# Expert choice between a Mamba stage and an expert stage: limits summed ahead into a second bank, ranks without masks, tables loaded during the search, first one-hot table in 128 operations

**Profile.** The page is one execution under the profiler, slowest core; times in us unless marked ns, Lnnn a source line. Parts: engine busy times, 40 slices in busy tenths (PEclk is TensorE's granted clock), DMA queues, the critical chain, the costliest instruction groups (busy, mean ns, idle before and its releaser), DMA issues. The chain is left out here.

```text
span 4932.0 us, 78342 instructions
## 1 busy us (share of the span) xinstructions
PE 4398.5 (89%) x24781; PEld 2639.9 (54%) x24781; DVE 3934.9 (80%) x5062; ACT 3381.2 (69%) x5220; POOL 3804.5 (77%) x1388
## 2 busy tenths in 40 slices
PE   7999999999999999999999999999961899999990
PEld 3555555555555555555555555555531566666660
DVE  4999999999999999999999999999967543334325
ACT  4888888888888888888888888888853222222225
POOL 2888888888888888888888888888830577777753
PEclk9999999999999999999999999999975999999995
DMA  1111112111111111111111121111111233333327
GB/s 60 61 53 53 61 53 70 63 61 53 61 53 61 53 61 62 64 59 61 53 53 61 53 70 62 61 53 61 53 50 37 54 72 72 73 73 73 73 52 276
DMA packets 148746, 321.35 MB, mean 65 GB/s; under 512 B 35236, under 2 KB 110052, under 8 KB 127508
## 3 DMA queue, kind: packets, MB, share of 16 engines
q1 hardware_dynamic: 115092, 265.29, 16.1%
q0 software_dynamic: 28672, 34.69, 4.4%
q10 hardware_dynamic: 4608, 16.78, 0.8%
HBM read 245.24 MB, written 71.47 MB: 64 GB/s over the span
## 5 line engine op out<-in xcount | busy, mean ns | idle before, releaser
L924 POOL TENSOR_TENSOR sb_h<-sb_dtu,sb_b_row 128x2048 f32<-128x2048 f32 x512 | 2313.5, 4543 | 292.5 <-PE hT_ps L424 211.0
L788 DVE TENSOR_TENSOR_SCAN sb_h<-da_ps,sb_state,sb_h 128x512 f32<-128x512 f32 x1536 | 1888.2, 1268 | 97.9 <-ACT da_ps L645 90.9
L645 ACT ACTIVATE da_ps<-sb_dt,sb_a_neg 128x512 f32<-128x512 f32 x2050 | 1401.3, 690 | 276.1 <-DVE sb_h L788 264.4
L424 PEld LDWEIGHTS hT_ps<-sb_ident,sb_h 128*128 128x128 f32 x8208 | 923.6, 141 | 1026.3 <-issue 578.5
L424 PE MATMUL hT_ps<-sb_ident,sb_h 128*128 128x128 f32 x8208 | 1215.4, 280 | 141.6 <-ACT sb_chT L655 107.5
L655 ACT ACTIVATE sb_chT<-hT_ps,sb_cT 128x512 f32<-128x512 f32 x1026 | 700.5, 683 | 279.0 <-PE hT_ps L424 278.7
L804 DVE SCALAR_TENSOR_TENSOR sb_yT<-hT_ps,sb_cT,sb_yT 128x512 f32<-128x512 f32 x1026 | 754.0, 735 | 54.0 <-PE hT_ps L424 44.8
L788 DVE TENSOR_TENSOR_SCAN sb_h<-da_ps,sb_h 128x512 f32<-128x512 f32 x512 | 603.1, 1210 | 68.8 <-ACT da_ps L645 55.6
L434 PE MATMUL sum_ps<-sb_chT,sb_ident 64*64 64x512 f32 x4104 | 562.8, 617 | 52.1 <-ACT sb_chT L655 47.1
L358 PE MATMUL f_ps<-sb_u,sb_conv_d 128*128 128x512 f32 x1088 | 536.8, 594 | 1.6 <-ACT sb_uc L588 1.6
L1612 POOL DMA_INDIRECT rows_x<-sb_give,sb_idx x128 | 417.5, 3262 | 72.2 <-issue 41.9
(11 more groups left out here) (204 smaller groups left out, 5222.0 us busy)
## 6 DMA issues: line engine op xcount, KB each, us to landing
sb_b_row<-b_rows SPq DMA_DIRECT2D x130, 1024.0 KB, 4.7
sb_w<-in_W SPq DMA_DIRECT2D x32, 1024.0 KB, 6.9
sb_xT<-in_xT SPq DMA_DIRECT2D x34, 512.0 KB, 3.6
rows_table<-sb_row SPq DMA_DIRECT2D x33, 514.0 KB
sb_xk<-in_x SPq DMA_DIRECT2D x33, 512.0 KB, 5.1
rows_x<-sb_row SPq DMA_DIRECT2D x33, 512.0 KB
sb_x_f<-rows_x SPq DMA_DIRECT2D x32, 512.0 KB, 4.7
out<-sb_out_f ACTq DMA_DIRECT2D x32, 512.0 KB, 4.8
```

The source lines that it names most:

```text
L424: t = pe.transpose(hT_ps[:, 0 if q in ON_ACT else 1, m * P:(m + 1) * P], h[:, slot, m, q * P:(q + 1) * P], ident[:])
L645: act.activation(da_ps[:, m % 2, :], dt[:, slot, m, :], ACT.Exp, scale=a_neg[:, m, n:n + 1]).then_inc(decayed.sem, 1)
L788: dve.tensor_tensor_scan(h[:, n % 4, m, :], da_ps[:, m % 2, :], h[:, n % 4, m, :], before, ALU.mult, ALU.add).then_inc(scanned.sem, 1)
L924: pool.tensor_tensor(h[:, n % 4], dtu[:, slot], b_row[:, n // GN % 2, n % GN, :].unsqueeze(1).to_broadcast([P, M, CH]), ALU.mult).then_inc ...
```

**Old kernel.**

| what | us |
|---|---|
| measured time, median of 3 | 4933.1 (4932.68 to 4933.36) |
| profiled execution: time, span | 4933.96, 4932.0 |
| search rounds, first count to last total (3679.74 to 3766.22) | 86.5 |
| one round (3690.38 to 3695.67) | 5.29 |
| ScalarE in that round: 2048 columns, start to read-out | 1.91 |
| ScalarE in that round: 1280 columns, start to read-out; end | 1.25; 3693.81 |
| eight row scalings of 256 f32 columns, first expert | 2.19 |
| split, 2048 columns of 32 bits, start to next start (3792.85 to 3793.99) | 1.14 |
| operation that makes `taken`, 2048 columns | 2.28 |
| fc1 of the first expert starts; one fc1 on TensorE | 3848.87; 27.63 |
| one-hot table of the second expert starts | 3857.96 |

**Task.**

```python
x = layernorm(x + mamba(x))
xn = rmsnorm(x) * norm_weight
logits = xn @ router_weight.T + router_bias          # 16384 tokens x 16 experts
probs = softmax(logits, axis=-1)
_, idx = top_k(logits.T, 1024)                       # per expert
h = gelu(einsum('ecd,efd->ecf', xn[idx], fc1_weight) + fc1_bias)
y = einsum('ecf,edf->ecd', h, fc2_weight) + fc2_bias
gates = take_along_axis(probs.T, idx, axis=1)
output = scatter_add(idx, y * gates) / scatter_add(idx, gates)   # where a token was taken
x = layernorm(x + output)
```

**Modification.** The limits' matmul of round r+1 is issued after the sign sums of round r, into the other of two PSUM banks. VectorE counts 576 instead of 768 columns for the second candidate, ScalarE 1472 instead of 1280. The ranks of the tied entries are put behind all entries above the threshold, so that ranks beyond the capacity get a high part over 8, which no one-hot row matches; the two maskings and one sum go, and the shares get one more comparison. Six small tables are loaded in the search's block. The first expert's low one-hot table is made by 128 comparisons of 128 columns with a per-partition scalar, from a copied f32 table; later experts' as before.

```diff
-            SPL = 3 * TJ // 8
+            SPL = 9 * TJ // 32
...
+                    for dst, src in ((iota_lo, "iota_lo"), (iota_hi, "iota_hi"), (block_no, "block_no"),
+                                     (part_no, "part_no"), (nw_k, "nw_col"),
+                                     (fold, "fold")):
+                        sp.dma_start(dst[:], d[src]).then_inc(ex_in, 16)
...
-                        n = done(dve.tensor_scalar(passed[:, 0:3], cnt_ps[:, 0:3], 0.0, 0.0, ALU.is_ge, ALU.add,
+                        n = done(dve.tensor_scalar(passed[:, 0:3], cnt_ps[:, r % 2, 0:3], 0.0, 0.0, ALU.is_ge, ALU.add,
                                                    accum_out=passes[:]))
...
-                    dve.tensor_copy(before_n[:], cnt_ps[:, 2:4])
-                    dve.tensor_scalar(need[:], cnt_ps[:, 0:1], -1.0, float(K), ALU.mult, ALU.add).then_inc(cut_ops, 1)
+                    dve.tensor_copy(before_n[:], cnt_ps[:, 0, 2:4])
+                    dve.tensor_copy(n_all_above[:], cnt_ps[:, 0, 0:1]).then_inc(cut_ops, 1)
                     dve.wait_ge(cut_ops, 1)
                     ones = one[:].to_broadcast([P, TJ])
-                    dve.tensor_tensor_scan(n_above[:], ones, above[:], before_n[:, 0:1], ALU.mult, ALU.add)
-                    dve.tensor_tensor_scan(n_tied[:], ones, tied[:], before_n[:, 1:2], ALU.mult,
-                                           ALU.add).then_inc(cut_ops, 1)
+                    dve.tensor_tensor_scan(n_above[:], ones, above[:], before_n[:, 0:1], ALU.mult, ALU.add).then_inc(cut_ops, 1)
+                    dve.tensor_tensor_scan(n_tied[:], ones, tied[:], before_n[:, 1:2], ALU.mult, ALU.add).then_inc(cut_ops, 1)
                     dve.wait_ge(cut_ops, 2)
-                    dve.scalar_tensor_tensor(tied[:], n_tied[:], need[:], tied[:], ALU.is_le, ALU.mult)
-
-                    dve.scalar_tensor_tensor(n_above[:], n_tied[:], need[:], n_above[:], ALU.min,
-                                             ALU.add).then_inc(cut_ops, 1)
+                    dve.tensor_tensor(above[:], above[:], n_above[:], ALU.mult).then_inc(cut_ops, 1)
                     dve.wait_ge(cut_ops, 3)
-                    dve.tensor_tensor(above[:], above[:], tied[:], ALU.add).then_inc(cut_ops, 1)
-                    dve.wait_ge(cut_ops, 4)
-                    dve.tensor_tensor(above[:], above[:], n_above[:], ALU.mult).then_inc(cut_ops, 1)
+                    dve.scalar_tensor_tensor(tied[:], n_tied[:], n_all_above[:], tied[:], ALU.add, ALU.mult).then_inc(cut_ops, 1)
                     dve.wait_ge(cut_ops, 5)
-                    dve.tensor_scalar(slot_i[:], above[:], float(P - 1), None, ALU.add).then_inc(cut_ops, 1)
+                    dve.scalar_tensor_tensor(slot_i[:], above[:], float(P - 1), tied[:], ALU.add, ALU.add).then_inc(cut_ops, 1)
...
+                    def begin(r):
+                        pe.matmul(cnt_ps[:, r % 2, 0:3], same[:], limits[:], start=True, stop=False, skip_group_check=True)
+
+                    begin(0)
                     for r in range(ROUNDS):
                         pe.wait_ge(counted, r + 1)
-                        pe.matmul(cnt_ps[:, 0:3], same[:], limits[:], start=True, stop=False, skip_group_check=True)
-                        pe.matmul(cnt_ps[:, 0:3], twice[:], at_least[:], start=False, stop=False, skip_group_check=True)
+                        pe.matmul(cnt_ps[:, r % 2, 0:3], twice[:], at_least[:], start=False, stop=False,
+                                  skip_group_check=True)
                         pe.wait_ge(signed, r + 1)
-                        pe.matmul(cnt_ps[:, 0:3], same[:], sign_sums[:], start=False, stop=True,
+                        pe.matmul(cnt_ps[:, r % 2, 0:3], same[:], sign_sums[:], start=False, stop=True,
                                   skip_group_check=True).then_inc(totalled, 1)
+                        if r + 1 < ROUNDS:
+                            begin(r + 1)
...
-                for dst, src in ((iota_lo, "iota_lo"), (iota_hi, "iota_hi"), (block_no, "block_no"),
-                                 (part_no, "part_no"), (nw_k, "nw_col"),
-                                 (fold, "fold")):
-                    sp.dma_start(dst[:], d[src]).then_inc(ex_in, 16)
...
+                    if not e.per and not e.base:
+                        dve.tensor_copy(first_lo[:], lo).then_inc(first_lo_made, 1)
                     dve.tensor_tensor(hot_hi[:], hi.unsqueeze(1).to_broadcast([P, KT, NB, J]),
                                       iota_hi[:].unsqueeze(2).to_broadcast([P, KT, NB, J]),
                                       ALU.is_equal).then_inc(hots, 1)
-                    dve.tensor_tensor(hot_lo[:], lo.unsqueeze(3).to_broadcast([P, NB, J, P]),
-                                      iota_lo[:].unsqueeze(1).unsqueeze(1).to_broadcast([P, NB, J, P]),
-                                      ALU.is_equal).then_inc(hots, 1)
+                    if e.per or e.base:
+                        dve.tensor_tensor(hot_lo[:], lo.unsqueeze(3).to_broadcast([P, NB, J, P]),
+                                          iota_lo[:].unsqueeze(1).unsqueeze(1).to_broadcast([P, NB, J, P]),
+                                          ALU.is_equal).then_inc(hots, 1)
+                    else:
+                        dve.wait_ge(first_lo_made, 1)
+                        for b in range(NB):
+                            for j in range(J):
+                                op = dve.tensor_scalar(hot_lo[:, b, j, :], iota_lo[:], first_lo[:, b, j:j + 1], None,
+                                                       ALU.is_equal)
+                        op.then_inc(hots, 1)
...
-                    dve.scalar_tensor_tensor(taken[:], chosen, 0.0, odds[:], ALU.is_gt, ALU.mult).then_inc(share_ops, 1)
+                    dve.scalar_tensor_tensor(taken[:], chosen, 0.0, odds[:], ALU.is_gt, ALU.mult).then_inc(in_list, 1)
+                    dve.wait_ge(in_list, 1)
+                    dve.scalar_tensor_tensor(taken[:], chosen, float(KT), taken[:], ALU.is_le, ALU.mult).then_inc(share_ops, 1)
```

More of the change, by code:

```diff
@@ L1010, in sem @@
             return ctx.enter_context(nc.semaphore(name))
+        iota_lo = sb("iota_lo", [P, P], BF16)
+        iota_hi = sb("iota_hi", [P, KT, J], BF16)
+        block_no = sb("block_no", [P, NB, J], BF16)
+        part_no = sb("part_no", [P, 1])
+        nw_k = sb("nw_k", [P, KD])
+        fold = sb("fold", [P, 2 * KT])
+        ex_in, in_list = sem("ex_in"), sem("in_list")
+        NC2 = 6
         slot_lo = sb("slot_lo", [P, NB, P], BF16)
@@ L1055, in experts_phase @@
             before_n = sb2("before_n", [P, 2])
-            need = sb2("need", [P, 1])
-            cnt_ps = ctx2.enter_context(nc.psum_tensor("cnt_ps", [P, CH], F32))
+            n_all_above = sb2("n_all_above", [P, 1])
+            cnt_ps = ctx2.enter_context(nc.psum_tensor("cnt_ps", [P, 2, CH], F32))
             cut_ps = ctx2.enter_context(nc.psum_tensor("cut_ps", [P, 2, 8 * P], BF16))
@@ L1208, in _ @@
                     pe.wait_ge(tries_set, 2)
+                    def begin(r):
+                        pe.matmul(cnt_ps[:, r % 2, 0:3], same[:], limits[:], start=True, stop=False, skip_group_check=True)
+                    begin(0)
                     for r in range(ROUNDS):
                         pe.wait_ge(counted, r + 1)
-                        pe.matmul(cnt_ps[:, 0:3], same[:], limits[:], start=True, stop=False, skip_group_check=True)
-                        pe.matmul(cnt_ps[:, 0:3], twice[:], at_least[:], start=False, stop=False, skip_group_check=True)
+                        pe.matmul(cnt_ps[:, r % 2, 0:3], twice[:], at_least[:], start=False, stop=False,
+                                  skip_group_check=True)
                         pe.wait_ge(signed, r + 1)
-                        pe.matmul(cnt_ps[:, 0:3], same[:], sign_sums[:], start=False, stop=True,
+                        pe.matmul(cnt_ps[:, r % 2, 0:3], same[:], sign_sums[:], start=False, stop=True,
                                   skip_group_check=True).then_inc(totalled, 1)
+                        if r + 1 < ROUNDS:
+                            begin(r + 1)
                     pe.wait_ge(counted, ROUNDS + 1)
-                    pe.matmul(cnt_ps[:, 0:2], same[:], counts[:], start=True, stop=True)
-                    pe.matmul(cnt_ps[:, 2:4], before[:], counts[:], start=True, stop=True).then_inc(totalled, 1)
+                    pe.matmul(cnt_ps[:, 0, 0:2], same[:], counts[:], start=True, stop=True)
+                    pe.matmul(cnt_ps[:, 0, 2:4], before[:], counts[:], start=True, stop=True).then_inc(totalled, 1)
                     pe.wait_ge(cut_ops, 8)
@@ L1247, in _ @@
                                        accum_out=sign_sums[:, 1:2]).then_inc(signed, 1)
[L1250 to L1254, removed]
         b1 = sb("b1", [P, 2, FT])
@@ L1262, in experts_phase @@
         where_f = sb("where_f", [P, KT])
+        first_lo, first_lo_made = sb("first_lo", [P, NB, J]), sem("first_lo_made")
```

(6 more changed lines are left out.)

**Estimate beforehand.** One dependent chain (rounds, cut, first list) was taken to count in full, with the experts behind it bound by TensorE. Terms -8.2 - 3.7 - 3.8 + 4.1 + 0.25 + 2.0 = -9.4 us gave 4923.8 us, range 4919.5 to 4928.0.

**Outcome.** Run time stayed within half a per cent, down by 0.19%.

The changed kernel takes 4923.63 us (median of 15 runs, 4920.38 to 4927.32) against 4933.1 us (median of 15 runs, 4931.2 to 4935.99). The ratio is 0.9981, with a 95% interval of 0.9974 to 0.9988: faster by 9.5 us, or 0.19%. The profiled execution took 4921.55 us, with a span of 4919.7 us.

The account below looks back on a forecast made before the run.

Parts of the forecast that it names:

- Rounds: Sixteen search rounds: with limits summed ahead and VectorE's count shorter, sign sums start 0.51 us earlier a round, 8.2 us less.
- Cut: From the first masking operation to the first split: three operations of five remain and one wait goes, 3.7 us less.
- Tables: Before the first list: VectorE's 3.80 us wait nearly all goes with tables loaded during the search, 3.8 us less.
- One-hot: First expert's low one-hot table: 128 comparisons take 21.2 us against 17.2 us, 4.1 us more, plus 0.25 us copy.
- The way to the other side: First one-hot table: each small comparison takes 0.25 us, the first list 15 us longer, the time about 4935 us.
- Shares: Before the second expert's list: one more 2.3 us operation, of which 2.0 us adds to the time.
- the list's lead over TensorE: Second expert's list was taken as ready about 0.3 us before TensorE finished the first fc1.
- the two outcomes: Whole kernel time: faster by over 0.2%, chance 0.45, or within 0.2%, chance 0.50.

**Why the prediction was right in the sum, and where its terms were off.**

The time was predicted as 4923.8 us, from 4919.5 to 4928.0, and measured as 4923.63 us. The main cause of the gain: in each of sixteen search rounds VectorE and ScalarE count, TensorE adds up with nothing to overlap it, and the change took one of TensorE's three matmuls (the one of the limits, which are known ahead) off that chain. The rounds went from 86.48 to 77.53 us. With the rounds put back alone, the kernel took 4934.78 us against 4936.16 us for the kernel before on the same chip, and nothing measurable of the gain was left.

- **Rounds: predicted -8.2 us, measured -8.95 us.** In a round TensorE adds three things one after another, each a pair of passes: the limits, VectorE's counts and ScalarE's sign sums. The mechanism held: with the limits summed ahead and the shorter count on VectorE, the sign sums start when ScalarE is done, as the counts' pair is through by then. They start 3.65 us after the round's start instead of 4.15 us, so 0.50 us earlier, where 0.51 us was predicted. The term that was mis-sized is the tail from the sign sums' start to VectorE's reading of the total. It was left at 0.67 us, as it was behind a queue; on an idle TensorE it is 0.62 us. That makes 0.55 us a round in fifteen rounds, and the first round, where ScalarE starts early and isn't waited for, got 0.70 us shorter. With only VectorE's count put back to 768 columns the rounds took 79.55 us, so the limits alone bring 6.9 of the 8.95 us. In one round the limits alone bring 0.42 us and the shorter count alone 0.20 us; together they bring 0.55 us, so they overlap by 0.07 us. TensorE's granted clock is 0.50 in the rounds of both kernels, its level of 1.2 GHz, so the clock has no part in the difference.
- **Cut: predicted -3.7 us, measured -3.80 us.** Putting the tied entries behind the others in rank makes the masking needless. Three operations over 2048 columns remain of five, the last of them slower by 1.1 us than the one that it replaces. No run put the old cut back alone; the number is read from the traces, where all seven kernels with the new cut take 22.83 to 22.84 us for the stage and the kernel before 26.63 us.
- **Tables: predicted -3.8 us, measured -3.83 us with the copy of the scalars in it.** With the tables late again, VectorE stood 3.73 us for them. The load of the logits takes 12.7 and 13.05 us in the two kernels with late tables and 12.8 to 13.4 us in the six with early ones, so no harm to it can be told from the spread.
- **One-hot: predicted +4.1 and +0.25 us for the copy, measured +3.67 and about +0.1 us.** The mechanism was right and the size a little high: the comparisons were put at 0.16 to 0.17 us each, 21.2 us in all, and take 0.1625 us, 20.8 us in all. The way to the other side, 0.25 us for each, did not come about: one comparison lasts 0.249 us in the trace, but the next one starts 0.1625 us after that one's start. With 256 comparisons of half the width the table took 37.35 us. Taken as a fixed start and a price per column, that gives an estimate of 0.129 us for each start and 0.033 us for 128 columns. This term made the kernel slower: with the single operation put back, the table took 17.13 us again and the way from there to the first fc1 stayed the same within 0.05 us. The columns cost 0.26 ns each in the small comparisons by this estimate, and 17.13 us / 16384 = 1.05 ns in the single operation. The Trainium skill, page "VectorE: DVE Perf Modes", section "The perf-mode tier table", lists tensor_scalar on bf16 at a 4x rate and tensor_tensor at 2x. The trace agrees in the order and not in the ratio, which is four here and not two. The same page of the Trainium skill, section "The TRN2 errata — SBUF-src ops pay a fixed extra latency per instruction", says that many small tiles pay a fixed latency each time, and advises at least 512 elements. This case agrees: at 128 columns the start is 80% of the operation and eats the fourfold rate.
- **Shares: predicted +2.0 us before the second list, measured +1.65 us there and +0.56 us behind it.** The shares say how much each expert gives to a token, and VectorE now needs a second comparison for them. The step that failed is the wait: only the second expert's list was seen to be late. The shares are also stored, gathered again as the first expert's gates, and copied by VectorE ahead of the second index, by which the second expert's rows are gathered. In the changed kernel this copy ends last: it came 0.69 us after TensorE had begun the list's last matmul (the fold), where it was 0.03 us before. From the first fc1's start to the first gather of the second expert's rows it took 39.17 us before, 41.40 us after, and 39.19 us with the second comparison left out; from there to the third expert's fold it was 58.2 us in all three. So the comparison costs 2.2 us, once, about its own 2.32 us on VectorE. That less than 2.0 us of it showed before the list comes from a misreading in the forecast: the list's lead over TensorE was put at 0.3 us, by another expert's fc1 of 27.63 us, but the first fc1 took 28.06 us in the kernel before, and the lead was 0.76 us.

The terms measured sum to -10.1 us in the two traces, against -9.4 us predicted and -9.5 us between the medians. The closeness of the last two is partly luck. The rounds' gain was put 0.75 us too small, and the tables, the copy and the one-hot table together 0.7 us too dear; 0.2 us more for the shares and some 0.6 us in stages that were taken as unchanged went the other way; and the Mamba stage, which the change doesn't touch, moves by several microseconds from one execution to another. The gain of 0.19% (0.12 to 0.26%) lies at the edge between the two outcomes that were given chances of 0.45 and 0.50, over and within 0.2%, and doesn't tell them apart.

**What to carry to other kernels.**

Where one engine adds up what two others counted, take off the shared engine all that is known ahead, and balance the two with that in place: with the constant part still in line, the shorter count was worth 0.20 us a round, and without it 0.13 us, because the other counter ended last. Before a large operation is cut into small ones for a faster rate per column, multiply the start of a small one by their number: 128 starts of 0.129 us (an estimate from two widths) are 16.5 us, nearly the whole of the 17.1 us that were to be beaten. An operation added to a side path (the shares here) is to be followed along every reader of its result: here the 2.2 us came through the gates, gathered from the stored shares, and not through the list alone.

**What was not expected of the hardware.**

A pair of small f32 matmuls passes to VectorE in 0.62 us on an idle TensorE and in 0.67 to 0.68 us behind another pair, counted from the start of its weight load. Both are seen in the changed kernel: the first round, where ScalarE was early, queues (3681.28 to 3681.95), the later ones don't (3686.07 to 3686.69). What the queued pair waits for within its 0.05 us no row shows. Stages that the change doesn't touch vary more than most of its terms: over the eight profiles the Mamba stage's last VectorE operation started between 3655.5 and 3661.8 us, and the way from the third fold to the end took 985.7 to 989.1 us. Terms of 2 us in a kernel of 4.9 ms are therefore read in the stage, not in the whole time.
